# State-space block with a gated expert layer: the scan's low parts before the block-diagonal write, narrow products and row transposes between halves of two projections

### Which function is being tuned?

```python
# x: (8, 256, 32, 32): 8 batches of 1024 tokens, 256 channels, float32
xz = silu(in_proj_w @ ln_c(x) + in_proj_b)           # 256 -> 768 channels
x_ssm, res, gate = split(xz, 3)
xf = silu(depthwise_conv3(x_ssm) + dw_b)
x_h = gather(xf, perm)                               # a token order for each of 2 heads
dt, B, C = split(dbc_w @ xf + dbc_b)                 # 2 x (1 + 8 + 8) = 34 channels
dt = softplus(dt)                                    # dt, B, C gathered by perm too
h[n] = exp(dt[n] * A) * h[n-1] + dt[n] * B[n] * x_h[n]     # 8 states, along 1024 tokens
y[n] = sum_s(h[n] * C[n]) + D * x_h[n]
y = gather(y, inverse perm) * silu(gate) + res
x = x + silu(out_proj_w @ y + out_proj_b)
t = tokens(x)
out = t + sum_e(weight_e * (ln_t(t) @ expert_w[e] + expert_b[e]))    # 8 experts
```

### What was edited?

In the scan, VectorE does `rows_low` of the next chunk before `whole_kernel` of the chunk before, not after it. In the first stage, TensorE does the last group of a batch's projection, the narrow products, the row transposes, and the first group of the next batch's projection in pieces that alternate. On GpSimd the softplus is cut behind its second step: the inverse deviation of the next batch comes between the two parts, where it came after both.

```diff
-            def softplus_front(b):
+            def softplus_power(b):
 
                 own = Steps(pool, soft_front, b)
                 pool.wait_ge(neg_ready.sem, neg_ready.at(b, 2))
...
                 own.did(pool.tensor_scalar(sp[:, 2, :], sp[:, 1, :], 2.0, None, ALU.add))
                 own.settle()
+                return own
+
+            def softplus_ratio(own):
+
                 own.did(pool.tensor_tensor(sp[:, 2, :], sp[:, 2, :], minus[:, :], ALU.pow))
...
                 if b:
-                    softplus_front(b - 1)
+                    front = softplus_power(b - 1)
                 deviations(b + 1)
                 if b:
+                    softplus_ratio(front)
                     softplus_back(b - 1)
...
-            def in_proj(b, par, lo, hi):
+            def in_proj(b, par, lo, hi, halves=(0, 1)):
                 for m in range(lo, hi):
-                    for hf in range(2):
+                    for hf in halves:
...
-            def dbc_by_tokens(b):
-
-                pe.wait_ge(xf_ready.sem, xf_ready.at(b, KC))
-                pe.wait_ge(dbc_used.sem, dbc_used.at(b, 0))
-                for t in range(NT):
+            def dbc_by_tokens(b, lo=0, hi=NT):
+
+                if lo == 0:
+                    pe.wait_ge(xf_ready.sem, xf_ready.at(b, KC))
+                    pe.wait_ge(dbc_used.sem, dbc_used.at(b, 0))
+                for t in range(lo, hi):
...
-                last.then_inc(dbc_full.sem, 1)
+                if hi == NT:
+                    last.then_inc(dbc_full.sem, 1)
...
             def batch(b):
                 par, ahead = b % 2, b + 1 < NB
-                in_proj(b, par, 0, 1)
+                if b == 0:
+                    in_proj(b, par, 0, 1)
                 if ahead:
                     x_by_tokens(b + 1)
                 if ahead:
                     in_proj(b, par, 1, 5)
                     normalised_x(b + 1)
-                    in_proj(b, par, 5, MI)
-                    dbc_by_tokens(b)
-                    rows_by_tokens(b, 0, 4)
+                    in_proj(b, par, 5, MI, (0,))
+                    dbc_by_tokens(b, 0, TPH)
+                    in_proj(b, par, 5, MI, (1,))
+                    dbc_by_tokens(b, TPH, NT)
+                    rows_by_tokens(b, 0, 2)
+                    in_proj(b + 1, 1 - par, 0, 1, (0,))
+                    rows_by_tokens(b, 2, 4)
+                    in_proj(b + 1, 1 - par, 0, 1, (1,))
...
                 times_decay(c, 0)
+                if q + 1 < CHUNKS:
+                    rows_low(Chunk(q + 1))
                 if q:
                     whole_kernel(Chunk(q - 1))
-                if q + 1 < CHUNKS:
-                    rows_low(Chunk(q + 1))
```

More of the change, by code:

```diff
@@ L709, in _ @@
             gather_rows(Chunk(1))
-            softplus_front(NB - 2)
+            softplus_ratio(softplus_power(NB - 2))
             up_to_token(Chunk(0))
@@ L713, in _ @@
             up_to_token(Chunk(1))
-            softplus_front(NB - 1)
+            softplus_ratio(softplus_power(NB - 1))
             pool.wait_ge(rows_stored[0].sem, rows_stored[0].at(NB // 2, 0))
```

### Where does the old version spend its time?

The page is one execution under the profiler, slowest core; times in us unless marked ns, Lnnn a source line. Parts: engine busy times, 40 slices in busy tenths (PEclk is TensorE's granted clock), DMA queues, the critical chain, the costliest instruction groups (busy, mean ns, idle before and its releaser), DMA issues.

```text
span 998.2 us, 15647 instructions
## 1 busy us (share of the span) xinstructions
PE 908.4 (91%) x4658; PEld 705.1 (71%) x4658; DVE 751.2 (75%) x2015; ACT 535.2 (54%) x1037; POOL 468.1 (47%) x533
## 2 busy tenths in 40 slices
PE   3999999998686887876999999999999999999997
PEld 3787888886454554544777877777777877787776
DVE  5776878575686778777777878787878787787875
ACT  2777677778898879885333333333323333333330
POOL 2164578887686778876543433144133441340000
PEclk8999999999688889788999999999999999999999
DMA  5236775546446344533520412214014131040001
GB/s 172 85 88 214 195 193 146 167 78 211 138 135 170 118 138 141 174 110 126 196 87 21 169 34 82 94 42 168 24 39 147 42 123 66 21 168 21 21 4 40
DMA packets 63690, 110.07 MB, mean 110 GB/s; under 512 B 18539, under 2 KB 44437, under 8 KB 60565
## 3 DMA queue, kind: packets, MB, share of 16 engines
q1 hardware_dynamic: 54388, 90.23, 28.2%
q0 software_dynamic: 7168, 18.03, 6.3%
q10 hardware_dynamic: 2080, 1.19, 0.6%
HBM read 61.51 MB, written 47.92 MB: 110 GB/s over the span
## 4 chain that ended last, share of the span: by engine, by line
PE 62%; DVE 11%; DMA 11%; ACT 5%; issue 5%; SPq 3%; POOL 2%; ACTq 0%; DVEq 0%; POOLq 0%
PE bank L1440 32%; PE bank L1163 6%; PE bank L1376 5%; DMA bc_scratch<-r 4%; PE bank L1349 4%; DMA bl<-bc_scratch 3%; SPq L459 2%; PE bank L1404 2%; PE bank L1300 2%; PE bank L1173 2%; PE bank L1191 2%; PE bank L1388 1%; DMA score_scratch<-score 1%; DMA res_gate_scratch<-rg 1%; PE bank L1227 1%
## 5 line engine op out<-in xcount | busy, mean ns | idle before, releaser
L798 POOL TENSOR_TENSOR ssm<-ssm,rg 128x512 f32<-128x512 f32 x30 | 35.2, 1194 | 256.0 <-DVE ssm L1927 256.0
L1440 PE MATMUL bank<-wexph,xhl 128*128 128x512 f32 x512 | 144.0, 403 | 0.0
L1440 PE MATMUL bank<-wexph,cr 128*128 128x512 f32 x512 | 143.1, 401 | 0.0
L786 POOL DMA_INDIRECT xtm<-y_scratch,idxu x112 | 110.2, 984 | 61.3 <-issue 30.3
L1440 PEld LDWEIGHTS bank<-wexph,xhl 128*128 128x128 f32 x512 | 93.2, 188 | 22.5 <-DVE xf L2033 1.7
L1440 PEld LDWEIGHTS bank<-wexph,cr 128*128 128x128 f32 x512 | 93.4, 188 | 21.9 <-DVE ysb L2033 1.7
L729 POOL TENSOR_TENSOR sm<-sm,rg 128x512 f32<-128x512 f32 x80 | 102.5, 1282 | 12.7 <-DVE rg L1853 7.0
L1853 DVE TENSOR_TENSOR rg<-rg,bank 128x512 f32<-128x512 f32 x112 | 72.4, 679 | 40.5 <-PE bank L1300 32.7
L973 ACT ACTIVATE rg<-dists,aown 128x512 f32<-128x512 f32 x128 | 82.0, 719 | 0.2
L1440 PE MATMUL bank<-wexpl,xhl 128*128 128x512 f32 x256 | 80.6, 396 | 0.0
L1440 PE MATMUL bank<-wexpl,cr 128*128 128x512 f32 x256 | 80.4, 395 | 0.0
(11 more groups left out here) (314 smaller groups left out, 2081.2 us busy)
## 6 DMA issues: line engine op xcount, KB each, us to landing
xin<-in_x SPq DMA_DIRECT2D x16, 1024.0 KB, 5.6
res_gate_scratch<-rg SPq DMA_DIRECT2D x16, 1024.0 KB, 10.6
rg<-res_gate_scratch SPq DMA_DIRECT2D x8, 2048.0 KB
y_scratch<-ysb SPq DMA_DIRECT2D x16, 512.0 KB, 3.6
out<-stage SPq DMA_DIRECT2D x16, 512.0 KB, 2.7
rows_scratch<-stage SPq DMA_DIRECT2D x8, 580.0 KB, 8.3
bc_scratch<-r SPq DMA_DIRECT2D x16, 288.0 KB, 3.4
rows_scratch<-xr SPq DMA_DIRECT2D x6, 580.0 KB, 8.3
```

Source lines behind the costliest of these rows:

```text
L786: pool.indirect_dma_start(out=xtm[:, t, h * P:(h + 1) * P], out_offset=None, in_=y_d[b // GB].rearrange("q p s c -> (q p s) c"), in_offset ...
L1440: last = pe.matmul(bank[4 + i][:, :], x_[:, k, i * P:(i + 1) * P], w[:, 2 * ep * KC + k:2 * ep * KC + k + KC + 1:KC, :], start=(n + k == 0 ...
```

### How long did it take before?

| what | value |
|---|---|
| time, median of 3 runs | 996.92 us (996.76 to 998.22) |
| the profiled execution's own time | 1000.0 us |
| its span | 998.2 us |
| first stage, about | 0 to 235 us |
| scan, about | 235 to 460 us |
| TensorE busy (PE) | 908.4 us, 91% |
| VectorE busy (DVE) | 751.2 us, 75% |
| ScalarE busy (ACT) | 535.2 us, 54% |
| GpSimd busy (POOL) | 468.1 us, 47% |
| chain that ended last | PE 62%, DVE 11%, DMA 11%, ACT 5% of the span |

### What did the forecast say?

The prediction took the scan as bound by a loop through the B and C rows' store and reload, and the first stage by TensorE's speed. 997 - 8 (scan) - 3 (first stage) = 986 us, range 974 to 997.

### What happened to the run time?

The edit saved 1.1% of the run time.

The changed kernel takes 987.14 us (median of 4 runs, 985.28 to 991.86), the kernel before 997.57 us beside it (4 runs, 996.76 to 1000.48). The ratio is 0.9885, 95% interval 0.9852 to 0.9918: 10.4 us faster by the medians, 1.15% by the ratio, clear of the measurement.

A forecast was written before the change was run, and what follows sets the result against it.

The forecast's parts named there:

- 8 us from the scan: Scan: moving the low parts ahead of the block-diagonal write gains 0.5 to 0.7 us a chunk, 8 us, of at most 20 us.
- 3 us from the first stage: First stage: what remains of up to 11 us from TensorE's clock after the stall from later softplus takes most of it.
- The block-diagonal write stood on the loop: Scan: the write's two instructions, 0.67 and 0.69 us, stand on the binding loop directly before the low parts.
- the 1.4 us in the loop: Scan: about 1.4 us leaves the loop, for some 14 chunks at most 20 us; expected to arrive: 0.5 to 0.7 us a chunk.
- ScalarE and GpSimd swallow the rest: Scan: both are busy 11.4 of a chunk's 12.8 us; swallowing the scan's gain is part of the slower case, 1001 us, chance 0.10.
- The transposes take 3.4 us at clock 0.54: First stage, TensorE: 16 row transposes would take about 1.8 us at full clock, up to 1.6 us in seven batches, 11 us.
- Softplus ends later: First stage, GpSimd: softplus ends some 4.5 us later in a batch; the row store waits, with the residual store queued behind.
- the stall: End of first stage: the late residual store, taking 13 us, holds the last batch's projection and takes most of the clock's gain.
- The inverse deviation comes some 2 us earlier in one batch: First stage: in one batch it waits for GpSimd's 2.94 us power and comes about 2 us earlier there.

### Why was the prediction right?

Predicted were 986 us, 8 us from the scan and 3 us from the first stage; measured were 987.14 us (before: 997.57, ratio 0.9885, 0.9852 to 0.9918). **The main cause:** in the scan, the low parts no longer wait for the block-diagonal write, so the store of the next chunk's B and C rows starts earlier in every chunk. With that part alone the kernel took 986.97 us beside 994.41 us, ratio 0.9924 (0.9904 to 0.9944): 7.6 us. The first stage's parts alone gave 3.4 us (ratio 0.9966, 0.9943 to 0.9988). Both terms and their sum came out near the forecast: the scan's by the mechanism that was forecast, the first stage's in part by luck, as two sizes in it were too large and nearly cancelled.

- *The block-diagonal write stood on the loop of first product, low parts, store and reload of the B and C rows.* Right. Before, the write's two instructions (0.67 and 0.69 us) ended directly before the low parts; after, the low parts follow the first multiplication, and the chunks whose chain goes through the store took 11.5 to 13.2 us in the change's profile, where they took 12.4 to 13.5 us before (the chunk with an extra store of rows left out of both).
- *Of the 1.4 us in the loop, 0.5 to 0.7 us a chunk arrive.* The size was right. The mean interval between two chunks' stores was 12.99 us in four profiles with the old order and 12.31 us in seven with the new one, 0.68 us less (the interval with an extra store of rows left out, twelve intervals a profile).
- *ScalarE and GpSimd swallow the rest, since they are busy 11.4 of 12.8 us.* Borne out for ScalarE where the clock is high. In the seven profiles with the new order, 38 intervals at a granted clock of 0.95 or more took 11.68 us on average, and ScalarE was busy for 97% of that time (GpSimd for 85%), in 19 of them for over 99%. Taking some 2 us a chunk off ScalarE and giving VectorE 0.7 us made the kernel slower than the change (ratio 0.9963, 0.9940 to 0.9986), as VectorE was then busy 11.5 to 11.7 us a chunk; so VectorE stands close behind.
- *TensorE's granted clock in the scan: the prediction did not look at it.* In the same profiles, 39 intervals at less than 0.9 took 12.88 us, and ScalarE was busy for 88% of that time. With the old order 4 of 48 reached 0.95 (12.55 us), and 36 at less than 0.9 took 13.15 us: at the low clock only 0.3 us a chunk arrived. In the change's profile the chain runs through the matmuls that make y in four of the six intervals at less than 0.9, 1.71 us a pair at the low clock where 0.86 is possible; in the other two it runs through ScalarE and through the store. Whether the low clock makes these chunks long, or only comes with their longer waits, is not shown. Three extra matmuls in the wait ahead of the matmuls that make y, with the rows stored behind residual and gate, raised the mean clock of every execution (0.968 to 0.973, where the exchange of stores alone had 0.956 to 0.966), and the kernel took 978.94 us; but its ratio (0.9834, 0.9808 to 0.9861) is not apart from that of the exchange alone (0.9861, 0.9839 to 0.9883).
- *The transposes take 3.4 us at clock 0.54 behind narrow products, and 1.8 us at full clock.* The mechanism was right: 1.8 us at 1.00 in every batch of the changed kernel. Any order with the wide matmuls between, or the narrow products halved, did it (one execution each). The size was too large: the prediction took up to 1.6 us in each of seven batches, 11 us. In three profiles of the old order only 12 of 21 batches lost the clock, and these took 1.3 us longer on average (3.38 for 2.04 us on TensorE's timeline), which makes an estimate of some 5 us. TensorE's reordering alone, without the cut of softplus, gained 5.0 us (ratio 0.9950, 0.9933 to 0.9967).
- *Softplus ends later, the row store waits for it, and the residual store behind it holds the last batch; that takes most of the clock's gain.* Right in kind, too large in size. Counted from the start of the seventh batch's convolution, the next row store was issued 19.2 us later, where it was 15.6 us before: 3.6 us, with 4.5 us forecast. In the change's trace that convolution starts 9.0 us earlier than before (190.03 for 199.05 us), the end of the stage only 4.0 us (230.58 for 234.60). ScalarE waits 3.5 us there for the residual store, issued at 210.54 us behind the row store, and TensorE 2.6 us for the gathered rows of the first chunk. With the row store put behind the residual and gate stores the residual store was issued at 199.67 us and ScalarE's wait vanished. The scan then began at 228.18 and 229.57 us in two profiles, where four with the change's first stage had 231.68 to 234.67 us; the kernel took 981.56 us, ratio 0.9861 (0.9839 to 0.9883). But the cut of softplus alone cost only 1.7 us (ratio 1.0017, 1.0004 to 1.0030), and put beside the reordering it cost 1.6 us (3.4 us gained for 5.0 us, with intervals that overlap), where the prediction let the stall take some 8 of its 11 us. So 5.0 less 1.6 came out near 11 less 8: that the forecast of 3 us was met is in part luck.
- *The inverse deviation comes some 2 us earlier in one batch.* Right for that batch. It ended at 95.3 us for 99.2 us, of which about 2 us had been gained before it (VectorE's convolution there began at 86.5 for 88.5 us). That batch's gain did not make up for the later row stores.

On the queue, the Trainium skill, "DMA: Bandwidth & Descriptors", section "Queues, rings and completion order", says that descriptors of one issuing queue are consumed in order on each DMA engine. No run here shows that order by itself. What the traces show is the order of issue: behind the row store the residual store was issued at 210.54 us and released ScalarE 13.2 us later (223.72 us); ahead of it it was issued at 199.67 us, and ScalarE did not wait.

What stays open: whether the whole change would be faster without the cut of softplus. Without it the kernel took 985.49 us, ratio 0.9879 (0.9856 to 0.9902), within the interval of the change; with the row store put behind the residual and gate stores as well, 983.97 us, 0.9889 (0.9851 to 0.9928). The scan began at 230.47 and 227.78 us in these two, no later than with the cut and the same order of stores. Open is also what part of the scan's gain the low clock took.

### What carries over to other kernels?

Where a chunk's loop goes through a store and a reload, put what feeds the store ahead of everything else on that engine, and look at each step of the loop for work that only happens to stand there. Read the granted clock by stretch, not as a mean: narrow work can be paid for by the phase behind it, and wide matmuls that are due anyway, put between the two, kept the clock here. Matmuls without use, put into a short wait, raised the clock too, but that they saved time is not shown. When a stage gets faster, ask which transfer now comes too late, and whether it stands in its queue behind one that nobody needs yet.

### What did the runs show of the hardware?

The granted clock fell to its lower level while the profile counts TensorE as busy without a gap: 3.50 of 3.50 us in narrow products of 34 columns at 0.96, and then 0.54 in the transposes behind them. With 2.8 us of 512-column matmuls between the two it stayed at 1.00 in all seven batches of one execution. It does not fall every time: the same instructions ran at 1.00 in one batch and at 0.53 in the next of one execution, and in three executions of the old order the transposes were slow in 12 of 21 batches. The Trainium skill, "TensorE: Matmul & The Clock Gate", section "Why this matters for your kernels", ties such a loss to idle gaps between bursts of matmuls. In the scan the slow matmuls that make y stand behind such a gap, but one of 1.58 us is shorter than the gaps that section names. In the first stage there was no gap at all. The measurement decides: without a gap the clock fell all the same.
